# Causal attention: how the mask reaches the maxima and the probabilities

## The chip, the cores and the metric

The kernel runs on one core of a Trainium2 chip. The metric is the time of one execution on the device in microseconds (us). The core has five engines that run their own instruction queues and meet through semaphores: TensorE (PE; its weight loads are shown as PEld), VectorE (DVE), ScalarE (ACT), GpSimd (POOL) and SyncE (SP). Matrix products land in PSUM, which the kernel uses as eight banks of 128 x 512 values; all else lies in SBUF.

## The reference

Two decoder layers work on x of 1024 rows by 128. Each has a self attention, a cross attention to a context of 6404 rows and a mixture of experts, each ahead of which x is normalised. The change touches the first of these alone, the causal self attention of layer 0 with 16 heads of 8 columns:

```python
scores = jnp.einsum('bhqd,bhkd->bhqk', q, k) / jnp.sqrt(jnp.asarray(HEAD_DIM, dtype=x.dtype))
causal = jnp.tril(jnp.ones((s, s), dtype=bool))
scores = jnp.where(causal[None, None], scores, -jnp.inf)
probs = jax.nn.softmax(scores, axis=-1)
out = jnp.einsum('bhqk,bhkd->bhqd', probs, v)
```

All is in fp32, and the kernel keeps that accuracy by splitting queries and keys into three bf16 parts.

## The kernel before

`small_heads` (from line 141) computes both the causal attention (name `att0`, `causal` is true) and the cross attention of layer 0 (`att1`, without a mask). The cross attention runs through the same lines with other sizes, and so a line of it shows up in the trace in both stages; what is new or removed concerns `att0` only.

The work is cut into 16 units: 8 pairs of heads times two halves of 512 queries. For each unit two passes go over the scores.

- *Maxima.* An item ("m", n, c, qt, w) is a product of 128 queries with w keys for both heads of the pair (two banks, L450), of which VectorE takes the maximum over the keys (L647, one instruction per bank). In the first half of the queries (an even unit) four items have 128, 256, 384 and 512 keys. In the second half (an odd unit) four items have 512 keys each, all of them allowed, and four more reach 128 to 512 keys further. An item whose last 128 keys hold the diagonal is called diagonal here; there are eight in a pair of heads. When all items of a unit are in, L659 collects the maxima, TensorE turns them (an item "t", L462), and ScalarE writes their negatives into a spare row of the queries (L572), so that the second pass's products come out with the maximum taken off.
- *Probabilities.* A step holds two tiles of 128 keys. TensorE forms the scores with keys on the partitions and 512 queries in the columns (`score`, L489), ScalarE takes the exponentials into `prob` (L605), and TensorE sums the values with them (`weigh`, L515). An even unit has two steps, an odd one four. Tiles on the diagonal start at the first column that a query may see (`first_column`).

The mask is a matrix product in both passes: after the scores of a diagonal item, a product of an identity (`identb`) with `by_query` adds -1e30 above the diagonal in the same bank (L456); in `score` a product with `by_key` does the same (L495).

The order is written out ahead (`plan`). After the scores of step j come half of the items due in it, then the weighted sum of step j-1, then the other half. Items run some way ahead of the steps (`lead`). Of the eight banks four hold scores, one the weighted sums (`PV`), and three go round among the items; an item of two banks thus waits until VectorE has freed a bank of the item before it. The engines' queues are in order, so an item that waits holds up all that stands behind it on TensorE.

POOL sets up the mask's matrices at the kernel's start (L1783 to L1801), clears the stage's own tiles, and copies each pair's values into place (`stage_values`, L374). After four of these copies it clears, piece by piece, tiles of the cross attention that comes next (`spare`, which is `clear_cross`, L1740).

Of the kernel before, what the change touches and what calls it, by code (L numbers as in the profile page):

```python
# [140 lines left out]
def small_heads(nc, name, PS, ident, fold, keysT, krows, nkeys, wk, wv, qsrcT, wq, bq, kparts, qparts, Vall, Kst, Qm, Qs,  # L141
# [9 lines left out]

    scale = 1.0 / float(np.sqrt(DH))
# [132 lines left out]

    with ExitStack() as stack:
# [9 lines left out]
        top_piece = m.sb("top_piece", [P, 2, 2 * QT, NCH])  # L296
# [16 lines left out]
        scored, exped, pv_done = m.sem("scored"), m.sem("exped"), m.sem("pv_done")  # L313
        out_copied, out_turned, inverted = m.sem("out_copied"), m.sem("out_turned"), m.sem("inverted")
# [43 lines left out]
        def _(pool):  # L358
# [10 lines left out]
            pool.wait_ge(cleared, 1 if clear is None else 1 + CLEARS)  # L369

# [36 lines left out]
        def _(pe):  # L407
# [25 lines left out]
            def take(item):  # L433
# [4 lines left out]
                if item[0] == "m":  # L438
                    c, qt, w = item[2:]
                    if qt == 0 and c == 0:  # L440
                        pe.wait_ge(qm_loaded[g % 2], (g // 2 + 1) * LOADS)
                        if g >= 1:
                            pe.wait_ge(k_loaded[g % 2], (g // 2 + g % 2) * LOADS)
                    if qt == 0 and g == 0 and c % PIECE == 0:
                        pe.wait_ge(first_loaded[c // PIECE], LOADS)
                    at = n % HALVES * HALF + qt * P
                    diagonal = causal and c * HALF + w == at + P
                    for s in range(2):
                        rows = slice(64 * s, 64 * s + STRIP)
                        i = pe.matmul(PS[:, banks[item][s], 0:w], Qm[rows, g % 2, a, at:at + P],  # L450
                                      Kst[rows, g % 2, a, c * HALF:c * HALF + w], start=True, stop=True,
                                      tile_position=(64 * s, 0))
                    if diagonal:
                        identb, by_query, _ = masks
                        for s in range(2):
                            i = pe.matmul(PS[:, banks[item][s], w - P:w], identb[:, :], by_query[:, :], start=False,  # L456
                                          stop=True, skip_group_check=True)
                    i.then_inc(max_scored, 1)
                elif item[0] == "t":
                    pe.wait_ge(top_ready, n + 1)  # L460
                    for qt in range(QT):
                        i = pe.transpose(PS[:, banks[item][0], qt * P:(qt + 1) * P], top[:, qt, :], ident[:, :])  # L462
                    i.then_inc(top_turned, 1)
                else:
                    pe.wait_ge(out_copied, n + 1)
                    for qt in range(QT):
                        i = pe.matmul(PS[:, banks[item][0], qt * 64:(qt + 1) * 64], heads_out[:, qt * P:(qt + 1) * P],
                                      fold, start=True, stop=True)
                    i.then_inc(out_turned, 1)

            def score(j, par):
# [13 lines left out]
                diagonal = kt * P - n % HALVES * HALF  # L485
                masked = causal and diagonal >= 0
# [5 lines left out]
                if masked:  # L492
                    identb, _, by_key = masks
                    for s in range(2):
                        i = pe.matmul(PS[:, 2 * (e % 2) + s, lo:diagonal + P], identb[:, :],  # L495
                                      by_key[:, HALF - P - diagonal + lo:HALF], start=False, stop=True,
                                      skip_group_check=True)
                i.then_inc(scored, 1)

            def weigh(j):  # L500
# [3 lines left out]
                pe.wait_ge(exped, number(j, len(kts) - 1) + 1)  # L504
                if i == 0:
# [108 lines left out]
        def _(dve):  # L614
# [25 lines left out]
            def take(item):  # L640
                n = item[1]
                if item[0] == "m":
                    c, qt, w = item[2:]
                    dve.wait_ge(max_scored, maximum_number[item] + 1)
                    for s in range(2):
                        if not is_copied(item, s):
# [6 lines left out]
                    if maximum_number[item] + 1 == ends[n]:  # L653
                        dve.wait_ge(dve_freed, dve_of_unit[n])
                        if not causal:
# [1052 lines left out]
def decoder(nc, A, out):  # L1708
    with ExitStack() as stack:
# [14 lines left out]
        with ExitStack() as s_cross:  # L1724
# [15 lines left out]
            def clear_cross(pool, u):  # L1740

                if u <= 2:
                    s = u - 1
                    set_row(pool, Kcross, s, slice(0, NCTX), ONES2, cross_cleared)
                    pool.wait_ge(cross_cleared, 2 * s + 1)
                    set_row(pool, Kcross, s, slice(NCTX, NPAD), 0.0, cross_cleared)
                    pool.wait_ge(cross_cleared, 2 * s + 2)
                elif u == 3:
                    for s in range(2):
                        set_row(pool, Qmcross, s, slice(0, T), 0.0, cross_cleared)  # L1750
                        pool.wait_ge(cross_cleared, 5 + s)
                elif u == 4:
                    pool.memset(Vcross[:, :, :, :, :], 0.0).then_inc(cross_cleared, 1)
                    pool.wait_ge(cross_cleared, 7)

            with ExitStack() as s0:
# [6 lines left out]
                identb = a.sb("identb", [P, P], BF16)  # L1763
                by_query, by_key = a.sb("by_query", [P, P], BF16), a.sb("by_key", [P, 2 * HALF - P], BF16)
                with ExitStack() as s1:
# [16 lines left out]
                    def _(pool):  # L1782
                        pool.memset(ident[:, :], 0.0).then_inc(set_, 1)  # L1783
                        pool.memset(identb[:, :], 0.0).then_inc(set_, 1)
                        pool.memset(by_query[:, :], 0.0).then_inc(set_, 1)
                        pool.memset(by_key[:, :], 0.0).then_inc(set_, 1)
                        pool.memset(ones[:, :], 1.0).then_inc(set_, 1)
                        pool.wait_ge(set_, 5)
                        for t in (ident, identb):
                            pool.affine_select(out=t[:, :], in_=t[:, :], compare_op=ALU.not_equal, fill=1.0, base=0,  # L1790
                                               pattern=[[-1, P]], channel_multiplier=1).then_inc(made, 1)
# [4 lines left out]
                        pool.affine_select(out=by_query[:, :], in_=by_query[:, :], compare_op=ALU.is_ge, fill=MASKED,  # L1796
                                           base=0, pattern=[[-1, P]], channel_multiplier=1).then_inc(made, 1)

                        pool.affine_select(out=by_key[:, :], in_=by_key[:, :], compare_op=ALU.is_ge, fill=MASKED,
                                           base=-(HALF - P), pattern=[[1, 2 * HALF - P]],  # L1800
                                           channel_multiplier=-1).then_inc(made, 1)  # L1801

                def clear_self(pool, done):
                    for s in range(2):
# [8 lines left out]
                            kparts0, qparts0, Vall, Kstack, Qmax, Qscore, Vst, O, (identb, by_query, by_key),  # L1813
# [105 lines left out]
```

## Time and profile before

| what | value |
|---|---|
| time, median of 3 runs | 4169.25 us (4164.22 to 4173.83) |
| profiled execution: time / span | 4169.31 / 4167.0 us |
| mean granted TensorE clock | 0.938 of full |
| busy in the whole span: PE, DVE, ACT, POOL | 3681.0, 2697.0, 2113.2, 2452.4 us |
| causal attention, first score to last output | 42.5 to 267.5 us |
| cross attention of layer 0 and what lies around it | to about 1470 us |

Busy times overlap; they tell how full an engine is, not what ends a stage. The granted clock is the share of TensorE's pulses that were let through: 0.50 is 1.2 GHz and 1.00 is 2.4 GHz. Rows of the timeline merge instructions of one kind that follow each other: their length runs from the first start to the last end, and what stands in brackets is the time that the engine was idle before them and what ended it.

### The profile page before, as it was taken

The page shows a single profiled execution, that of the slowest core. Times are in us where ns is not written, and L with a number is a line of the kernel's source. Part 1 is how long each engine was busy: PE and PEld are TensorE (multiplying, and loading weights), DVE is VectorE, ACT ScalarE, POOL GpSimd, SP SyncE. Part 2 cuts the span into 40 slices and gives each one's busy share as a digit, 9 for nine tenths or more (in the row PEclk, how much of TensorE's full clock was granted, in tenths as well). Part 3 has the DMA queues.
Part 4 walks back from the last instruction along what each step waited for, and adds up shares of the span by engine and source line. Part 5 has one row for each costly group of instructions (what it writes and reads, how often), then busy time and mean ns, then how long its engine had stood idle before and what let it go on. Part 6 is the DMA issues. An engine that isn't in the chain of part 4 may idle for free. (4 is left out here: it accounts for less than half of the span.)

```text
span 4167.0 us, 57041 instructions
## 1 busy us (share of the span) xinstructions
PE 3681.0 (88%) x21368; PEld 1516.9 (36%) x21368; DVE 2697.0 (65%) x4163; ACT 2113.2 (51%) x2503; POOL 2452.4 (59%) x1245
## 2 busy tenths in 40 slices
PE   5875888888888889868999999999999999999699
PEld 2341222222222143433444444444444444444343
DVE  4547888888888423566676666667666667674232
ACT  2442888888888923434444444444444444444221
POOL 2205656656565300424787888878888888889700
PEclk6785999999999979868999999999999999999889
DMA  2013002002000010420010100110110011011100
GB/s 72 24 38 82 1 1 33 1 1 33 1 1 1 1 44 0 181 93 13 25 29 26 30 28 27 29 28 27 28 30 28 26 29 29 25 31 31 64 12 5
DMA packets 74152, 126.07 MB, mean 30 GB/s; under 512 B 10509, under 2 KB 26459, under 8 KB 73211
## 3 DMA queue, kind: packets, MB, share of 16 engines
q1 hardware_dynamic: 73308, 121.25, 10.3%
q8 instruction: 176, 2.88, 0.3%
q10 hardware_dynamic: 576, 1.18, 0.1%
q14 instruction: 92, 0.75, 0.1%
HBM read 87.76 MB, written 34.64 MB: 29 GB/s over the span
## 5 line engine op out<-in xcount | busy, mean ns | idle before, releaser
L1111 POOL TENSOR_TENSOR att_total<-att_total,att_prob 128x1024 f32<-128x1024 f32 x608 | 1569.5, 2581 | 342.9 <-ACT att_prob L1337 291.5
L1337 ACT ACTIVATE att_prob<-PS 128x1024 f32<-128x1024 f32 x816 | 791.6, 1021 | 1007.5 <-PE PS L1244 1003.6
L1380 DVE TENSOR_REDUCE att_top_piece<-PS 128x1 f32<-128x512 f32 (+1 forms) x1586 | 988.7, 665 | 349.1 <-PE PS L1186 339.4
L647 DVE TENSOR_REDUCE att_top_piece<-PS 128x1 f32<-128x512 f32 (+4 forms) x1680 | 1021.0, 651 | 235.4 <-PE PS L450 140.6
L605 ACT ACTIVATE att_prob<-PS 128x1024 f32<-128x1024 f32 (+2 forms) x912 | 863.8, 1004 | 187.7 <-PE PS L489 151.6
L1257 PE MATMUL PS<-att_prob,att_vals 128*64 128x512 f32 x3264 | 792.8, 606 | 3.7 <-issue 2.5
L450 PE MATMUL PS<-cross_Kstack,cross_Qmax 49*128 49x512 bf16 (+1 forms) x1664 | 330.3, 391 | 186.7 <-DVE att_top_piece L647 166.1
L515 PE MATMUL PS<-att_prob,cross_Vst 128*32 128x512 f32 x3264 | 443.8, 606 | 0.5 <-ACT att_prob L605 0.2
L382 POOL TENSOR_TENSOR att_stage<-att_stage,att_run 128x512 f32<-128x512 f32 x160 | 203.8, 1274 | 400.0 <-ACT att_stage L586 398.7
L1186 PE MATMUL PS<-att_k_hi,att_q_hi 64*128 64x512 f32 (+1 forms) x1664 | 382.1, 458 | 64.5 <-DVE att_top_piece L1380 63.6
L450 PEld LDWEIGHTS PS<-cross_Kstack,cross_Qmax 49*128 49x128 bf16 x1664 | 92.8, 93 | 685.3 <-DVE att_top_piece L647 517.3
L1231 PE MATMUL PS<-att_q_hi,att_k_hi 64*128 64x512 f32 x1632 | 328.8, 397 | 1.1 <-ACT att_prob L1337 1.1
L1231 PE MATMUL PS<-att_q_hi,att_k_lo 64*128 64x512 f32 x1632 | 324.9, 392 | 0.0
L1231 PE MATMUL PS<-att_q_lo,att_k_hi 64*128 64x512 f32 x1632 | 324.2, 391 | 0.0
L1257 PEld LDWEIGHTS PS<-att_prob,att_vals 128*64 128x64 f32 x3264 | 197.7, 136 | 336.3 <-issue 329.2
L1186 PEld LDWEIGHTS PS<-att_k_hi,att_q_hi 64*128 64x128 f32 x1664 | 164.4, 189 | 427.3 <-issue 276.3
L489 PE MATMUL PS<-cross_Qscore,cross_Kstack 49*128 49x512 bf16 x1632 | 258.0, 379 | 19.5 <-ACT att_prob L605 14.8
L1429 DVE TENSOR_TENSOR k_xn<-k_xn,att_prob 128x1024 f32<-128x1024 f32 x160 | 209.6, 1310 | 58.4 <-ACT att_prob L1337 58.4
L384 POOL TENSOR_SCALAR att_stage<-att_stage 128x512 f32<-128x512 f32 x160 | 237.4, 1484 | 14.0
L386 POOL TENSOR_TENSOR att_run<-att_run,att_stage 128x512 f32<-128x512 f32 x160 | 204.2, 1276 | 13.4
L1244 PE MATMUL PS<-att_minus_max,att_key_ones 32*128 32x512 f32 x1632 | 207.9, 498 | 0.0
L1394 DVE TENSOR_TENSOR att_k_lo<-PS,att_k_hi 128x512 fp32r<-128x512 f32 (+1 forms) x104 | 70.9, 682 | 202.1 <-ACT att_k_hi L1319 202.1
(250 smaller groups left out, 3320.3 us busy)
## 6 DMA issues: line engine op xcount, KB each, us to landing
att_vals<-values SPq DMA_DIRECT2D x192, 256.0 KB, 2.6
values<-mla_stage SPq DMA_DIRECT2D x24, 1024.0 KB, 4.2
f_w<-in_f_w SPq DMA_DIRECT2D x40, 256.0 KB, 5.3
cross_Kstack<-kparts SPq DMA_DIRECT2D x36, 204.0 KB
kparts<-att_prob SPq DMA_DIRECT2D x42, 128.0 KB, 1.8
att_vals<-values SPq DMA_DIRECT2D x16, 192.0 KB, 2.3
k_ctxT<-in_ctxT SPq DMA_DIRECT2D x1, 2448.0 KB
qparts<-att_prob SPq DMA_DIRECT2D x12, 128.0 KB, 1.8
```

The source lines that it names most:

```text
L384: pool.tensor_scalar(now, now, 0.0, None, ALU.max).then_inc(tile_ahead, 1)
L450: i = pe.matmul(PS[:, banks[item][s], 0:w], Qm[rows, g % 2, a, at:at + P], Kst[rows, g % 2, a, c * HALF:c * HALF + w], start=True, stop=Tr ...
L489: i = pe.matmul(PS[:, 2 * (e % 2) + s, lo:HALF], Kst[rows, g % 2, a, kt * P:(kt + 1) * P], Qs[rows, g % 2, a, n % HALVES * HALF + lo:(n % ...
L515: ins = pe.matmul(PS[r:r + 32, PV, lo:HALF], Vst[:, u % 2, kt, s, :], prob[:, j % RING, par, s, lo:HALF], start=(i == 0), stop=(kt + 2 >= ...
L605: act.activation(prob[:, j % RING, par, :, lo:HALF], PS[:, 2 * (e % 2):2 * (e % 2) + 2, lo:HALF], ACT.Exp, scale=scale).then_inc(exped, 1)
L647: dve.tensor_reduce(top_piece[:, n % 2, s * QT + qt, c:c + 1], PS[:, banks[item][s], 0:w], AX, ALU.max).then_inc(dve_freed, 1)
L1111: pool.tensor_tensor(so_far, so_far, prob[0:rows, j % RING, :, :], ALU.add).then_inc(summed, 1)
L1186: ins = pe.matmul(PS[:, bank_of(item, s), 0:w], q_hi[strip(s), n % QBUFS, qt * P:(qt + 1) * P], k_hi[strip(s), p % 2, c * HALF:c * HALF + ...
L1231: pe.matmul(PS[:, b + s, :], k[strip(s), p % 2, keys], q[strip(s), n % QBUFS, :], start=start, stop=False, tile_position=(s * DH2, 0))
L1257: i = pe.matmul(PS[strip(s), PV, :], vals[:, value_slot(n, kt // 4), kt % 4, strip(s)], prob[:, j % RING, s, :], start=(kt == 0), stop=(kt ...
L1337: act.activation(prob[:, j % RING, :, :].rearrange("p a b -> p (a b)"), PSf[:, b:b + 2 * HALF], ACT.Exp, scale=scale).then_inc(exped, 1)
L1380: dve.tensor_reduce(top_piece[:, n % 2, s * QT + qt, c:c + 1], PS[:, bank_of(item, s), 0:w], AX, ALU.max).then_inc(dve_freed, 1)
```

## The change

The two kinds of mask products go, and with them `identb`, `by_query` and `by_key`. A single fp32 tile `mask` (0 where a key is allowed, -1e30 above the diagonal) is made at the start.

- *Maxima.* For a diagonal item of more than 128 keys VectorE takes the maximum of the first w-128 columns as before. For the last 128 it adds `mask` and takes the maximum in one operation (`tensor_tensor_reduce`), which also writes the masked scores into a scratch tile `masked_scores`. The result goes to a further column of `top_piece`. A new semaphore `reduced` counts the shorter maxima, and a wait keeps two uses of a half of the scratch tile apart.
- *Probabilities.* The scores above the diagonal stay as they are, ScalarE takes their exponentials, and POOL sets them to zero in place (`affine_select`), for both heads of a tile at once. A new semaphore `masked` counts these, and `weigh` waits for it.
- *Clears.* `clear_cross` runs as a whole before the first copy of values, and no longer in pieces between copies.

```diff
+    masked_items = [item for item in maxima if causal and item[2] * HALF + item[4] == item[1] % HALVES * HALF +
+                    (item[3] + 1) * P]
...
+            if spare is not None:
+                spare(pool)
...
+                for par, kt in enumerate(steps[j][1]):
+                    diagonal = kt * P - n % HALVES * HALF
+                    if causal and diagonal >= 0:
+                        lo = first_column(n, kt, par, i)
+                        pool.wait_ge(exped, number(j, par) + 1)
+                        block_ = prob[:, j % RING, par, :, lo:diagonal + P]
+                        pool.affine_select(out=block_, in_=block_, compare_op=ALU.is_ge, fill=0.0, base=lo - diagonal,
+                                           pattern=[[0, 2], [1, diagonal + P - lo]],
+                                           channel_multiplier=-1).then_inc(masked, 1)
                 if n % HALVES == 0 and i == 1 and 1 <= u and u + 1 < PAIRS:
                     stage_values(u + 1)
-                    if spare is not None:
-                        pool.wait_ge(staged, u + 2)
-                        spare(pool, u)
...
-                    if diagonal:
-                        identb, by_query, _ = masks
-                        for s in range(2):
-                            i = pe.matmul(PS[:, banks[item][s], w - P:w], identb[:, :], by_query[:, :], start=False,
-                                          stop=True, skip_group_check=True)
...
-                if masked:
-                    identb, _, by_key = masks
-                    for s in range(2):
-                        i = pe.matmul(PS[:, 2 * (e % 2) + s, lo:diagonal + P], identb[:, :],
-                                      by_key[:, HALF - P - diagonal + lo:HALF], start=False, stop=True,
-                                      skip_group_check=True)
...
                 pe.wait_ge(exped, number(j, len(kts) - 1) + 1)
+                if masked_up_to[j]:
+                    pe.wait_ge(masked, masked_up_to[j])
...
+                        if diagonal:
+                            if w > P:
+                                dve.tensor_reduce(top_piece[:, n % 2, s * QT + qt, c:c + 1],
+                                                  PS[:, banks[item][s], 0:w - P], AX, ALU.max).then_inc(reduced, 1)
+                            if masked_number[item] >= 1:
+                                dve.wait_ge(dve_freed, freed[masked_items[masked_number[item] - 1], s][1])
+                            dve.tensor_tensor_reduce(out=masked_scores[:, s, :], in0=PS[:, banks[item][s], w - P:w],
+                                                     in1=masks[:, :], scale=1.0, scalar=MASKED, op0=ALU.add, op1=ALU.max,
+                                                     accum_out=top_piece[:, n % 2, s * QT + qt, NCH:NCH + 1]
+                                                     ).then_inc(dve_freed, 1)
```

On VectorE, the first four items of the program and the maximum over them; each bank is one instruction before (`top_piece` holds the maxima, `PS` is PSUM):

```order
L618 TENSOR_TENSOR att_prob<-att_prob 128x512 x2
L647 TENSOR_REDUCE att_top_piece<-PS 128x1 x8
L659 TENSOR_REDUCE att_top<-att_top_piece 128x2x4
L647 TENSOR_REDUCE att_top_piece<-PS 128x1 x16
```

The same place now, its first two items; the row named ISA with `masked_scores` adds the mask and reduces, the ISA row behind it writes the maximum out:

```order
L632 TENSOR_TENSOR att_prob<-att_prob 128x512 x2
L668 ISA att_masked_scores,att_top_piece<-PS,self_mask 128x128
L668 ISA att_top_piece 128x1
L668 ISA att_masked_scores,att_top_piece<-PS,self_mask 128x128
L668 ISA att_top_piece 128x1
L663 TENSOR_REDUCE att_top_piece<-PS 128x1
L668 ISA att_masked_scores,att_top_piece<-PS,self_mask 128x128
L668 ISA att_top_piece 128x1
```

An item of 128 keys takes four instructions in place of two, a wider diagonal item six; items without the diagonal are as they were.

On TensorE, two scores on the diagonal, an item and the weighted sum behind them in the second unit of the first pair, before:

```order
L489 MATMUL PS<-self_Qscore,self_Kstack 128x512 [waits att0_exped]
L489 MATMUL PS<-self_Qscore,self_Kstack 128x512
L495 MATMUL PS<-self_by_key,self_identb 128x128 x2
L489 MATMUL PS<-self_Qscore,self_Kstack 128x384 [waits att0_exped]
L489 MATMUL PS<-self_Qscore,self_Kstack 128x384
L495 MATMUL PS<-self_by_key,self_identb 128x128 x2
L450 MATMUL PS<-self_Kstack,self_Qmax 128x128 [waits att0_qm_loaded1,att0_k_loaded1,att0_dve_freed]
L450 MATMUL PS<-self_Kstack,self_Qmax 128x128
L456 MATMUL PS<-self_by_query,self_identb 128x128 x2
L515 MATMUL PS<-att_prob,self_Vst 32x512 [waits att0_exped]
```

The same place now:

```order
L507 MATMUL PS<-self_Qscore,self_Kstack 128x512 [waits att0_exped]
L507 MATMUL PS<-self_Qscore,self_Kstack 128x512
L507 MATMUL PS<-self_Qscore,self_Kstack 128x384 [waits att0_exped]
L507 MATMUL PS<-self_Qscore,self_Kstack 128x384
L475 MATMUL PS<-self_Kstack,self_Qmax 128x128 [waits att0_qm_loaded1,att0_k_loaded1,att0_dve_freed]
L475 MATMUL PS<-self_Kstack,self_Qmax 128x128
L529 MATMUL PS<-att_prob,self_Vst 32x512 [waits att0_masked,att0_exped]
```

The three pairs of mask products are gone, the rest stands in the same order, and the weighted sum has a second semaphore to wait for.

On POOL, from the last clear of the stage's own tiles on, before:

```order
L1809 MEMSET self_Vst 128x1024
L374 COPY self_Vst<-self_Vall 128x16x9 x3
L1738 MEMSET cross_Kstack 1x4x3202
L1738 MEMSET cross_Kstack 1x4x62
L374 COPY self_Vst<-self_Vall 128x16x9
```

And now:

```order
L1825 MEMSET self_Vst 128x1024
L1766 MEMSET cross_Kstack 1x4x3202
L1766 MEMSET cross_Kstack 1x4x62
L1766 MEMSET cross_Qmax 1x2048
L1766 MEMSET cross_Kstack 1x4x3202
L1766 MEMSET cross_Kstack 1x4x62
L1766 MEMSET cross_Qmax 1x2048
L1777 MEMSET cross_Vst 128x6528
L393 COPY self_Vst<-self_Vall 128x16x9 x2
L426 AFFINE_SELECT att_prob<-att_prob 128x2x128
L426 AFFINE_SELECT att_prob<-att_prob 128x2x256
```

The clears of the cross attention's tiles stand ahead of the first copies, and the selections follow, each behind the exponential that it waits for.

## Rows read from the trace of the kernel before

**Rows 1.** Windows: stretch, length, busy PE, PEld, DVE, ACT, POOL, clock, DMA, GB/s.

```profile
42.50:267.50 225.00, 186.65 (x1216) 73.22 (x1216) 106.97 (x240) 101.48 (x144) 33.18 (x13) 0.74 0.06 17
```

**Rows 2.** Waits from 42.5 to 267.5: total us, times, longest.

```profile
DVE att_top_piece L647 <- PE PS L456: 81.0, 56, 14.7
...
ACT att_prob L605 <- PE PS L495: 35.3, 29, 5.5
...
PE PS L450 <- DVE att_top_piece L647: 26.3, 43, 0.9
```

**Rows 3.** Timeline, a stretch that VectorE paces: start, us, instruction, idle before.

```profile
207.25 0.40 PE L450 MATMUL PS<-self_Kstack,self_Qmax 49*128 49x256 bf16 x2 [0.48 <-DVE att_top_piece L647]
...
207.59 0.39 PE L456 MATMUL PS<-self_by_query,self_identb 128*128 128x128 bf16 x2
...
208.01 0.76 DVE L647 TENSOR_REDUCE att_top_piece<-PS 128x1 f32<-128x256 f32 x2 [0.71 <-PE PS L456]
```

**Rows 4.** Timeline, a stretch that TensorE paces.

```profile
218.28 0.39 PE L489 MATMUL PS<-self_Qscore,self_Kstack 49*128 49x512 bf16 x2
...
218.60 0.28 PE L495 MATMUL PS<-self_by_key,self_identb 128*128 128x128 bf16 x2
...
218.92 1.73 ACT L605 ACTIVATE att_prob<-PS 128x1024 f32<-128x1024 f32 x2 [0.18 <-PE PS L495]
...
221.60 1.05 PE L515 MATMUL PS<-att_prob,self_Vst 128*32 128x512 f32 x8
...
223.23 1.29 DVE L647 TENSOR_REDUCE att_top_piece<-PS 128x1 f32<-128x512 f32 x2 [1.31 <-PE PS L456]
```

**Rows 5.** Groups by form, 42.5 to 267.5: busy us, mean ns, idle before.

```profile
L647 DVE TENSOR_REDUCE att_top_piece<-PS 128x1 f32<-128x512 f32 x96 | 61.4, 686 | 22.3 <-PE PS L456 14.4 <-PE PS L450 7.8
...
L456 PE MATMUL PS<-self_by_query,self_identb 128*128 128x128 bf16 x128 | 22.8, 274 | 0.0
...
L495 PE MATMUL PS<-self_by_key,self_identb 128*128 128x128 bf16 x112 | 17.1, 238 | 0.0
L647 DVE TENSOR_REDUCE att_top_piece<-PS 128x1 f32<-128x384 f32 x32 | 16.4, 553 | 25.5 <-PE PS L456 25.5
...
L647 DVE TENSOR_REDUCE att_top_piece<-PS 128x1 f32<-128x256 f32 x32 | 12.1, 420 | 13.8 <-PE PS L456 13.7
...
L647 DVE TENSOR_REDUCE att_top_piece<-PS 128x1 f32<-128x128 f32 x32 | 7.8, 286 | 27.4 <-PE PS L456 27.3
...
L672 DVE TENSOR_TENSOR k_O<-PS,att_inv 128x64 f32<-128x64 f32 x16 | 3.6, 225 | 0.6
L495 PE MATMUL PS<-self_by_key,self_identb 128*128 128x256 bf16 x16 | 3.4, 294 | 0.0
L667 DVE RECIPROCAL att_inv<-PS 128x8 f32<-128x8 f32 x16 | 3.3, 207 | 40.9 <-PE PS L467 40.9
```

**Rows 6.** Windows of single stretches, columns as in rows 1.

```profile
42.50:91.00 48.50, 36.93 (x182) 13.11 (x182) 26.43 (x58) 13.37 (x19) 0.00 (x0) 0.50 0.09 28
...
186.06:200.13 14.07, 14.07 (x94) 5.32 (x94) 4.22 (x12) 8.68 (x12) 0.00 (x0) 0.74 0.00 1
...
212.78:224.31 11.53, 11.01 (x94) 4.40 (x94) 4.80 (x14) 8.58 (x12) 0.00 (x0) 1.00 0.01 2
```

**Rows 7.** Timeline: POOL's preparations and copies, and the first weighted sum.

```profile
3.16 0.28 POOL L1796 TENSOR_SCALAR_AFFINE_SELECT self_by_query<-self_by_query 128x128 bf16<-128x128 bf16 x1
3.41 0.93 POOL L1799 TENSOR_SCALAR_AFFINE_SELECT self_by_key<-self_by_key 128x896 bf16<-128x896 bf16 x1
...
6.59 1.22 DVE L107 TENSOR_REDUCE norm_stat<-k_x 128x8 f32<-128x1024 f32 x1 [6.59 <-PEq L58]
...
27.68 1.13 POOL L374 COPY self_Vst<-self_Vall 128x144 f32<-128x144 f32 x2
...
69.42 1.94 PE L515 MATMUL PS<-att_prob,self_Vst 128*32 128x512 f32 x8
```

**Rows 8.** Timeline: the first maxima.

```profile
43.34 3.53 DVE L647 TENSOR_REDUCE att_top_piece<-PS 128x1 f32<-128x128 f32 x8 [14.71 <-PE PS L456]
```

More of the change, by code:

```diff
@@ L284, in first_column @@
         return 0 if not causal or at < 0 or (par == 1 and i == 0) else at
+    masked_items = [item for item in maxima if causal and item[2] * HALF + item[4] == item[1] % HALVES * HALF +
+                    (item[3] + 1) * P]
+    masked_number = {item: i for i, item in enumerate(masked_items)}
+    reduced_up_to = [2 * len([i for i in masked_items if i[1] <= n and i[4] > P]) for n in range(UNITS)]
+    masked_up_to, count = [], 0
+    for n, kts in steps:
+        count += len([kt for kt in kts if causal and kt * P >= n % HALVES * HALF])
+        masked_up_to.append(count)
     with ExitStack() as stack:
@@ L295, in small_heads @@
             stage, run = m.sb("stage", [P, STAGE, HALF]), m.sb("run", [P, HALF])
-        top_piece = m.sb("top_piece", [P, 2, 2 * QT, NCH])
+        top_piece = m.sb("top_piece", [P, 2, 2 * QT, NCH + causal])
+        if causal:
+            masked_scores = m.sb("masked_scores", [P, 2, P])
         top = m.sb("top", [P, QT, P])
@@ L446, in take @@
                     at = n % HALVES * HALF + qt * P
-                    diagonal = causal and c * HALF + w == at + P
                     for s in range(2):
@@ L644, in take @@
                     dve.wait_ge(max_scored, maximum_number[item] + 1)
+                    diagonal = causal and c * HALF + w == n % HALVES * HALF + (qt + 1) * P
                     for s in range(2):
-                        if not is_copied(item, s):
+                        if diagonal:
[8 more added lines that the diff above has]
+                                                     ).then_inc(dve_freed, 1)
+                        elif not is_copied(item, s):
                             dve.tensor_reduce(top_piece[:, n % 2, s * QT + qt, c:c + 1], PS[:, banks[item][s], 0:w], AX,
@@ L654, in take @@
                         dve.wait_ge(dve_freed, dve_of_unit[n])
+                        if causal:
+                            dve.wait_ge(reduced, reduced_up_to[n])
                         if not causal:
@@ L1783, in _ @@
                         pool.memset(ident[:, :], 0.0).then_inc(set_, 1)
-                        pool.memset(identb[:, :], 0.0).then_inc(set_, 1)
-                        pool.memset(by_query[:, :], 0.0).then_inc(set_, 1)
-                        pool.memset(by_key[:, :], 0.0).then_inc(set_, 1)
+                        pool.memset(mask[:, :], 0.0).then_inc(set_, 1)
                         pool.memset(ones[:, :], 1.0).then_inc(set_, 1)
[L1788 to L1791, printed above, removed]
+                        pool.wait_ge(set_, 3)
+                        pool.affine_select(out=ident[:, :], in_=ident[:, :], compare_op=ALU.not_equal, fill=1.0, base=0,
+                                           pattern=[[-1, P]], channel_multiplier=1).then_inc(made, 1)
+                        pool.affine_select(out=mask[:, :], in_=mask[:, :], compare_op=ALU.is_ge, fill=MASKED, base=0,
+                                           pattern=[[-1, P]], channel_multiplier=1).then_inc(made, 1)
                         pool.wait_ge(made, 1)
                         pool.tensor_tensor(fold, ident[:, 0:64], ident[:, 64:128], ALU.add).then_inc(made, 1)
[L1796 to L1801, printed above, removed]
                 def clear_self(pool, done):
```

28 lines of the change are left out of this document (11 added, 17 removed).

## The prediction

> **What bounds the kernel now.** I read the windows by stage first, then the waits of the one stage that the diff touches, then its timeline in order of time. The span of the profiled execution is 4167.0 us, its own time 4169.31 us, so 2.3 us lie around the span; the median of the runs is 4169.25 us, the same. The causal stage, from its first score to its last output, is 225.0 us of this, 5.4% [rows 1]. Nothing else of the kernel changes, so the sum is made there. In it TensorE is busy 186.7 us, VectorE 107.0, ScalarE 101.5 and POOL 33.2, and the granted clock is 0.74 of full on average: the stage lies partly at 1.2 and partly at 2.4 GHz.
>
> The waits tell that no engine bounds it alone. VectorE waited 81.0 us for the mask products of its maxima (L456), ScalarE 35.3 us for the mask products of its scores (L495), and TensorE 26.3 us in 43 places for banks that VectorE had yet to free [rows 2]. The timeline shows where each holds. The stage repeats seven times from one pair of heads to the next, and each repeat has two halves:
> - *The half that VectorE paces.* The 512-wide items of the next unit and its four diagonal items come one behind the other. An item starts when VectorE has freed the bank of an earlier one: the 256-wide product at 207.25 waited 0.48 us for that, its mask followed at 207.59, and VectorE's two maxima stood idle for 0.71 us until the mask had landed [rows 3].
> - *The half that TensorE paces.* At 218.28 to 221.60 scores, masks and weighted sums stand without a gap, and VectorE waits 1.31 us before the diagonal 512-wide maximum [rows 4].
>
> **What goes.** 128 matmuls at L456 and 112 + 16 at L495, 22.8 + 17.1 + 3.4 = 43.3 us of busy time [rows 5], which overlaps with the neighbours. What a pair of them delays is read from ends: at 1.2 GHz the mask pair ends at 207.98 and the product ahead of it at 207.65, 0.33 us [rows 3]; at 2.4 GHz 218.88 against 218.67, 0.21 us [rows 4]. 128 pairs are thus 27 to 42 us of TensorE's queue.
>
> **What comes on VectorE.** A diagonal bank was one maximum over w columns. Now it is a maximum over w-128 (none for w = 128), then an instruction that adds the mask to 128 columns and takes their maximum, then one that writes the result out. 128 banks get the two new instructions, 96 of them keep a shorter maximum. The maxima cost 0.133 us per 128 columns (0.686 - 0.553) and 0.153 us besides [rows 5]; started back to back each is 0.04 us less than its duration (0.76 / 2 = 0.38 for 256 columns [rows 3] against 0.420). So a 128-wide maximum occupies 0.245 us. No row shows the new pair. The addition reads PSUM and SBUF as L672 does, which takes 0.225 us for 64 columns; 64 more at the maxima's rate make 0.29. The write-out lies between nothing and the smallest operation that reads PSUM, the reciprocal's 0.207 [rows 5]; I take the middle, 0.10. Together c = 0.39 us a bank. The lower end is 0.245 (like the 128-wide maximum, write-out free); the upper end 0.89, the duration of a full 512-wide maximum (0.686) with a whole reciprocal. At c = 0.39 a wide bank is held 0.39 - 0.133 = 0.257 us longer and a 128-wide one 0.145 longer: 96 x 0.257 + 32 x 0.145 = 29 us more on VectorE, 107 becoming 136 of 225.
>
> The Trainium skill's page "VectorE: DVE Perf Modes" has a rule against this in its section "Rules for kernel authors": do not fuse for speed, keep the count of instructions low. The fixed 0.153 us per maximum above agrees. The table in the same page's section "The TRN2 errata — SBUF-src ops pay a fixed extra latency per instruction" gives 120 cycles plus the columns at 0.96 GHz for a PSUM source, 0.26 us for the addition. With the same 0.10 behind it c would be an estimated 0.36, and the sum below 2 us lower.
>
> **What comes on POOL.** 64 selections over 2 x 128 columns (8 of them 2 x 256), each behind its exponential, and the weighted sum of that step waits for it. POOL selected 128 columns in 0.28 us and 896 in 0.93 [rows 7], 0.85 ns a column, so 256 cost 0.39 and 512 0.61. If the repeat of the pattern counts as a second instruction they cost 0.56; if its price is nothing, 0.28. Behind the waiting sum TensorE has the rest of the step's items and the next scores, for which ScalarE waits. Behind a selection POOL has only the next one and, once a pair, a copy of values. Ahead of the sum stand the next step's two scores, which wait for the same exponential; the last of them, without its mask, ends some 0.3 us after the exponential (0.39 long in rows 4, in a queue), so with two hand-overs of about 0.15 the sum waits some 0.35 us where TensorE is at 2.4 GHz, and little at 1.2.
>
> The clears for the next attention move ahead of the first copy of values: they are POOL's 33.2 us in the stage but for small copies [rows 1]. The first two copies started at 27.68 and took 1.13, so they are done by 62 and the first selections by 63. The first weighted sum began at 69.42 [rows 7]: 6 us of cover, and a cover lost would cost what the clears run over it, once. The preparing operations that go ended at 4.34, and VectorE began at 6.59, after the loads [rows 7]. Cost of both: nothing.
>
> **The sum, by place.**
> - *Head.* VectorE's first four diagonal items, 3.53 us from 43.34, stand ahead of everything [rows 8]. They grow by 2 x (0.145 + 3 x 0.257) = 1.8 us and start a mask earlier, 0.33: +1.5.
> - *VectorE-paced halves*, seven and the piece before the first. Where an item waits for a bank, the mask's 0.33 and the bank's +0.257 nearly cancel. The mask ahead of the weighted sum and that of the last item come off whole, and the two score masks lie under VectorE's time: -0.55 each on TensorE's arrival at the next half, -4.
> - *TensorE-paced halves.* Ten mask pairs stand in each. At 2.4 GHz throughout, the half is 11.53 us; with its first part at 1.2 it is 14.07 [rows 6]. In the fast kind ScalarE and the selections become late next: the diagonal 512-wide item comes 0.7 us earlier instead of 2, its two banks take 0.51 more, so the next half starts 0.2 earlier. In the mixed kind two or three masks more come off at 1.2 GHz: 0.85. In the first one, all at 1.2 [rows 6], about 2.7. By their number, 2 x 0.2 + 3 x 0.85 + 2.7 = -5.6.
> - *Last pair*, which has scores and no items: 12 masks less, but each sum behind its selection: -1.
>
> Together -9 us: 4160 us, its own range 4152 to 4168.
>
> **Rivals.**
> - *The masks come off whole.* If c is near 0.25 and the selections hide, VectorE's and POOL's parts cost nothing and most of the 27 to 42 us goes: about -25, 4144 us. For it: VectorE is idle half the stage. Against it: TensorE's 43 waits for VectorE.
> - *POOL takes the masks' place.* If a selection costs 0.8 us, twice the 0.39, because its pattern repeats for two heads and that of the rows did not, the 0.35 us becomes 0.75 in the 32 steps of the TensorE-paced halves and the last pair: +13, so 4173, no change to be measured. For it: the rows have no repeat. Against it: POOL is otherwise empty.
> - *VectorE becomes the bound, slower.* Place: the diagonal items, where eight banks a pair are held on the path in the VectorE-paced half and two in the other, less two that hide, eight, with eight in the head: 64 banks. Each 0.1 us on c is 6.4 us. It decides from c = 0.53, where the -9 is gone; at the upper end of 0.89 it is 64 x 0.5 = +32 on the sum, 4192 us.
> - *The clock falls more.* The granted clock was 0.50 for the first 48.5 us although TensorE was busy 36.9 of them [rows 6], and with fewer products TensorE does less. If every TensorE-paced half ran like the mixed or the slow kind, at 2.5 to 5 us each for six, that is +15 to +30 on the sum: about 4183. The Trainium skill's page "TensorE: Matmul & The Clock Gate", section "A second HAM failure mode: psum-queue depth-cycling", tells of this: short idle gaps between groups of products, for banks, make the clock swing. The trace agrees so far as the mean of 0.74 goes.
>
> **How the numbers follow.** What a measurement here can tell from no change is 0.2%, 8.3 us: below 4161 is faster, above 4177.6 slower. The forecast has 0.55, of which 0.30 lies below 4161. The rivals in their order: 0.13, 0.13, 0.10, 0.09. Faster is 0.30 + 0.13 = 0.43; slower is 0.08 each from the last two and 0.02 from POOL, 0.18; 0.39 is left for no change. The range of 4145 to 4180 leaves out half of the first rival and most of the last two, 0.2.
>
> **What would show it.** Right: the two new VectorE instructions together near 0.39 us a bank; VectorE near 136 us in the stage; the stage near 216 us; no wait of TensorE for POOL at 1.2 GHz and short ones at 2.4; the head 1.5 us longer. Wrong: TensorE waiting longer for VectorE than the 26.3 us by more than 15; waits for selections over 15 us in total; or low-clock stretches that add up to over 117 us, which is what a mean of 0.74 between 0.5 and 1 makes of 225.

## The result and the profile after

The changed kernel takes 4162.5 us (median of 20 runs, 4159.35 to 4171.59), the kernel before 4171.69 us in the same runs (20, 4163.8 to 4177.15). The ratio is 0.9985, 95% interval 0.9979 to 0.9992: 6 us, less than the 0.2% that the prediction counts as faster (the means lie 6.3 us apart, the medians 9.2, as 8 of the 20 times of the changed kernel lie at 4166 and above). The forecast was 4160, 9 us less than before. The steps behind it did not come out that way: one stretch gained more than forecast, another lost 7 us where 1 us of gain stood in the sum.

The profiled execution of after took 4171.59 us with a span of 4169.8, more than that of before. The reason lies behind the stage: the causal attention itself ended 6.0 us earlier, at 261.62 against 267.65, and later code, which is the same in both, took 8.8 us more. So the stage is compared, and not the two spans.

Windows of after, the stage (columns as in [rows 1]):

```profile
42.50:261.60 219.10, 165.71 (x960) 60.65 (x961) 113.21 (x464) 100.31 (x144) 45.76 (x76) 0.66 0.06 19
```

Against [rows 1] TensorE is busy 21 us less, VectorE only 6 us more, and the granted clock is 0.66 instead of 0.74. A clock of 0.66 over 219.1 us is 2 x 0.34 x 219.1 = 149 us at 1.2 GHz, where it was 117.

Groups by form of after, VectorE and POOL (columns as in [rows 5]):

```profile
L668 DVE CUSTOM_DVE_ANT_0 att_masked_scores<-PS,self_mask 128x128 f32<-128x128 f32 x128 | 34.9, 282 | 25.8 <-PE PS L475 25.8
...
L668 DVE DVE_READ_ACCUMULATOR2_ANT att_top_piece<- 128x1 f32 x128 | 10.7, 83 | 0.0
L663 DVE TENSOR_REDUCE att_top_piece<-PS 128x1 f32<-128x128 f32 x32 | 9.2, 289 | 7.8 <-PE PS L475 7.8
...
L426 POOL TENSOR_SCALAR_AFFINE_SELECT att_prob<-att_prob 128x256 f32<-128x256 f32 x56 | 22.0, 406 | 165.4 <-ACT att_prob L619 165.0
...
L426 POOL TENSOR_SCALAR_AFFINE_SELECT att_prob<-att_prob 128x512 f32<-128x512 f32 x8 | 5.0, 619 | 3.6 <-ACT att_prob L619 3.6
```

Timeline of after, VectorE at the start of the stage, which answers to [rows 8]:

```profile
44.60 0.29 DVE L668 CUSTOM_DVE_ANT_0 att_masked_scores<-PS,self_mask 128x128 f32<-128x128 f32 x1 [15.70 <-PE PS L475]
44.81 0.08 DVE L668 DVE_READ_ACCUMULATOR2_ANT att_top_piece<- 128x1 f32 x1
44.81 0.29 DVE L668 CUSTOM_DVE_ANT_0 att_masked_scores<-PS,self_mask 128x128 f32<-128x128 f32 x1
45.02 0.08 DVE L668 DVE_READ_ACCUMULATOR2_ANT att_top_piece<- 128x1 f32 x1
45.02 0.29 DVE L663 TENSOR_REDUCE att_top_piece<-PS 128x1 f32<-128x128 f32 x1
45.23 0.28 DVE L668 CUSTOM_DVE_ANT_0 att_masked_scores<-PS,self_mask 128x128 f32<-128x128 f32 x1
```

Read the starts: 44.60, 44.81, 45.02, 45.23. The mask instruction lasts 0.28 us but the next one starts 0.21 behind it, and the read starts together with the next instruction. So c, the time that the new pair of instructions adds to a bank, is 0.21 us; the sum had 0.39.

Waits of after, 42.5 to 261.6 (columns as in [rows 2]):

```profile
ACT att_prob L619 <- PE PS L507: 74.1, 29, 7.2
...
PE PS L475 <- DVE att_top_piece L673: 18.7, 26, 1.1
...
PE PS L475 <- DVE att_top_piece L668: 16.4, 26, 0.9
...
PE PS L529 <- POOL att_prob L426: 0.8, 2, 0.5
```

TensorE waits 35.1 us for VectorE (26.3 in [rows 2]) and 0.8 us for selections. Where, then, did the gain go? The column of maxima that ends each unit (the small TENSOR_REDUCE into `att_top`) cuts the stage: the first one is at 46.9 in before and 48.4 in after, the last one at 237.1 and 224.0. From first to last it took 190.2 us and takes 175.6: 14.6 us less. From the last one to the output's transposes it took 30.6 and takes 37.6: 7 us more. This stretch has scores and no items, and 12 pairs of mask products went from it: it is what the prediction calls the last pair, though it also holds the second half of the pair before. Windows of it, before and then after (the clock is the third number from the end):

```profile
237.07:267.65 30.58, 26.40 (x196) 11.59 (x197) 2.33 (x11) 18.69 (x26) 0.00 (x0) 0.88 0.00 1
```

```profile
224.01:261.62 37.61, 32.85 (x172) 12.61 (x173) 2.34 (x11) 18.68 (x26) 4.95 (x12) 0.61 0.00 0
```

With 24 products fewer TensorE is busy 6.4 us longer, and idle 0.6 us longer: nearly all of the 7 us is products that run slower. TensorE turns finished sums five times in this stretch (L467, now L487), which cuts it into pieces. Timeline of before, then of after:

```profile
238.27 1.81 PE L467 MATMUL PS<-cross_fold,att_heads_out 128*128 128x64 f32 x8
...
244.90 1.11 PE L467 MATMUL PS<-cross_fold,att_heads_out 128*128 128x64 f32 x8
...
253.93 1.10 PE L467 MATMUL PS<-cross_fold,att_heads_out 128*128 128x64 f32 x8
...
258.92 1.11 PE L467 MATMUL PS<-cross_fold,att_heads_out 128*128 128x64 f32 x8
...
265.09 1.08 PE L467 MATMUL PS<-cross_fold,att_heads_out 128*128 128x64 f32 x8 [0.82 <-ACT att_heads_out L592]
```

```profile
225.22 1.80 PE L487 MATMUL PS<-cross_fold,att_heads_out 128*128 128x64 f32 x8
...
232.15 1.97 PE L487 MATMUL PS<-cross_fold,att_heads_out 128*128 128x64 f32 x8
...
243.85 1.97 PE L487 MATMUL PS<-cross_fold,att_heads_out 128*128 128x64 f32 x8
...
250.95 1.97 PE L487 MATMUL PS<-cross_fold,att_heads_out 128*128 128x64 f32 x8
...
259.03 1.08 PE L487 MATMUL PS<-cross_fold,att_heads_out 128*128 128x64 f32 x8 [0.81 <-ACT att_heads_out L606]
```

Eight equal products take 1.11 us in before from 244.90 on, and 1.97 in after up to 250.95: the clock shows in the length of a row. The pieces between were 6.63, 9.03, 4.99, 6.17 and are 6.93, 11.70, 7.10, 8.08. Windows of the second and third piece, before and then after:

```profile
244.90:253.93 9.03, 8.55 (x77) 3.31 (x73) 0.43 (x2) 5.81 (x10) 0.00 (x0) 1.00 0.00 0
253.93:258.92 4.99, 3.97 (x37) 1.62 (x33) 0.43 (x2) 3.52 (x5) 0.00 (x0) 1.00 0.01 3
```

```profile
232.15:243.85 11.70, 10.22 (x60) 3.12 (x56) 0.43 (x2) 5.79 (x9) 3.37 (x8) 0.65 0.01 1
243.85:250.95 7.10, 6.95 (x35) 2.55 (x32) 0.43 (x2) 4.26 (x5) 0.00 (x0) 0.50 0.00 0
```

The theory to test: the masks' removal is cheap on VectorE and POOL, but the clock falls and takes back part of it, the last pair above all (clock theory). The rival: the selections stand in the way of the sums (POOL theory). Runs more than 1.5% above the fastest of their kernel count as slow, and the differences between kernels given below are between medians without them.

### The profile page after: what moved, and what is told of

Same layout as the page of the kernel before. It is cut to its first block and busy times, and to the rows that moved or that the text cites. A ratio compares the mean times of both kernels' runs of the same rounds, so it can differ in the third digit from the quotient of the medians.

```text
span 4169.8 us, 56870 instructions
## 1 busy us (share of the span) xinstructions
PE 3669.2 (88%) x21112; PEld 1509.4 (36%) x21112; DVE 2702.5 (65%) x4387; ACT 2112.1 (51%) x2503; POOL 2476.1 (59%) x1305
## 3 DMA queue, kind: packets, MB, share of 16 engines
q1 hardware_dynamic: 73308, 121.25, 10.2%
## 5 line engine op out<-in xcount | busy, mean ns | idle before, releaser
L1408 DVE TENSOR_REDUCE att_top_piece<-PS 128x1 f32<-128x512 f32 (+1 forms) x1586 | 988.2, 665 | 350.9 <-PE PS L1214 341.3
L673 DVE TENSOR_REDUCE att_top_piece<-PS 128x1 f32<-128x512 f32 (+1 forms) x1552 | 963.7, 664 | 155.4 <-PE PS L475 141.5
## 6 DMA issues: line engine op xcount, KB each, us to landing
cross_Kstack<-kparts SPq DMA_DIRECT2D x36, 204.0 KB
```

Of the source, the lines that this page charges most:

```text
L673: dve.tensor_reduce(top_piece[:, n % 2, s * QT + qt, c:c + 1], PS[:, banks[item][s], 0:w], AX, ALU.max).then_inc(dve_freed, 1)
L1408: dve.tensor_reduce(top_piece[:, n % 2, s * QT + qt, c:c + 1], PS[:, bank_of(item, s), 0:w], AX, ALU.max).then_inc(dve_freed, 1)
```

## The experiments

The whole kernels spread by 12 to 13 us from run to run, so all kernels but the last end behind the stage's output projection. "Main" is from the first column of maxima to the last, "last pair" from there to the transposes, both from the one profiled run, whose time stands ahead of them; the clock is its mean from 42.5 to the transposes. The kernel before, run whole beside each group of experiments, took 4169.4, 4169.8 and 4173.2 us, so the groups compare to about 0.1%.

| kernel | median of all runs (range) | median of the runs up to 1.5% above the fastest (count) | profiled run | main | last pair | clock |
|---|---|---|---|---|---|---|
| s_before | 281.79 (279.39 to 286.88) | 281.0 (4 of 6) | 279.4 | 186.2 | 30.6 | 0.76 |
| s_after | 273.07 (272.18 to 274.49) | 273.1 (4 of 4) | 272.8 | 174.2 | 37.6 | 0.67 |
| s_maxima_only | 270.71 (270.20 to 271.56) | 270.7 (4 of 4) | 270.2 | 177.6 | 30.8 | 0.72 |
| s_select_only | 288.28 (284.29 to 292.26) | 287.0 (3 of 6) | 291.7 | 191.4 | 37.7 | 0.64 |
| s_score_zeros | 274.24 (272.55 to 280.12) | 273.4 (4 of 6) | 280.1 | 182.9 | 35.9 | 0.69 |
| s_nomask_score | 267.53 (266.93 to 275.04) | 267.5 (5 of 6) | 267.5 | 173.7 | 33.7 | 0.73 |
| s_no_mask_max | 264.94 (258.78 to 272.85) | 259.4 (2 of 6) | 272.9 | 174.6 | 37.6 | 0.65 |
| s_filler | 259.00 (256.35 to 261.31) | 257.0 (3 of 6) | 257.0 | 162.0 | 34.0 | 0.85 |
| s_tail_filler | 271.52 (269.13 to 272.58) | 271.5 (4 of 4) | 272.0 | 174.8 | 35.3 | 0.69 |
| s_nomask_filler | 257.82 (252.02 to 261.45) | 252.0 (1 of 6) | 252.0 | 159.0 | 31.4 | 0.88 |
| s_before_filler | 291.99 (285.78 to 295.11) | 286.7 (2 of 6) | 285.8 | 183.7 | 38.2 | 0.78 |

**The two short kernels.**

```diff
-        experts(nc, "f0", PS, ident, xn, xnT, x, A, ones_row, False)
-
-        layernorm(nc, "norm3", x, xn, xnT, ident, PS)
...
```

> The kernel before, ended behind the output projection of the causal attention (everything later is left out), so that the stage of 225.0 us is most of the time and the later stages add no spread. The profile of the whole kernel has the next layer norm at 275.19 us; with the store of x some 280 us. All theories expect the same stage as in the whole kernel: about 225 us, some 116 us of it at 1.2 GHz, TensorE waiting 26 us for VectorE. It is the measure for the other short kernels.

> The changed kernel, ended at the same place. Clock theory (the new VectorE pair is cheap, 0.21 us a bank, but with fewer products the clock is granted less, and that takes most of it back): 5 to 7 us under the short kernel before, 135 to 150 us at 1.2 GHz against 116. Rival (the 147 us of low clock in the one profile was chance; the later stages hid a larger gain): 10 to 20 us under it, low clock near 116 us.

The change is worth 7.9 us here, between the two theories' numbers for it, with the clock as the clock theory has it (0.67 over 216.5 us is 143 us at 1.2 GHz). The first products started at 43.93 in s_before and at 42.90 in s_after, the other way round than in the whole kernels (42.58 and 44.12): the later start of after is spread of the loads that they wait for, and nothing points at the moved clears.

**Each part alone.** Against the changed kernel, first without the selection, then without the masked maxima:

```diff
-                        pool.affine_select(out=block_, in_=block_, compare_op=ALU.is_ge, fill=0.0, base=lo - diagonal,
...
+                        i = pe.matmul(PS[:, 2 * (e % 2) + s, lo:diagonal + P], identb[:, :],
+                                      by_key[:, HALF - P - diagonal + lo:HALF], start=False, stop=True,
```

```diff
-                            dve.tensor_tensor_reduce(out=masked_scores[:, s, :], in0=PS[:, banks[item][s], w - P:w],
...
+                            i = pe.matmul(PS[:, banks[item][s], w - P:w], identb[:, :], by_query[:, :], start=False,
```

> Ended at the same place; VectorE adds the mask to the maxima as in the changed kernel, the scores keep their 64 pairs of mask products, and POOL selects nothing. If the parts add up: maxima and selections share the 6 us, so 2 to 4 us under the short kernel before. Clock theory: with half of the small products left the clock falls less, so this half alone gains as much as the whole change or more, 5 to 10 us, with 120 to 135 us at 1.2 GHz. If VectorE's new pair costs on the path more than the mask products gave (c over 0.53 us): slower than the short kernel before.

> Ended at the same place; the maxima keep their identity products and VectorE takes plain maxima as in the kernel before, POOL sets the masked probabilities to zero. Parts that add up: 2 to 4 us under the short kernel before. Clock theory: 4 to 8 us, low clock 115 to 130 us. If the selection stands in the way of the weighted sum: TensorE waits for POOL by more than 5 us and the time is no lower.

The maxima alone gain 10.2 us, the selection alone loses 6.1: the parts do not share the gain, the one makes it and the other gives 2.4 us of it back. The last pair takes 30.6 and 30.8 us in the two kernels that keep the score products, 37.6 and 37.7 in the two that select in their place, whatever the maxima do. TensorE waits 2.7 us in all for selections in s_select_only, which explains neither the 7 us there nor the 5.2 in main; its clock of 0.64 makes some 169 us at 1.2 GHz, where the clock theory had 115 to 130. Its profiled run is near its slowest, so of main only this run is known. No kernel here leaves the score products out without selecting, so the runs do not tell these two apart.

**Score products back, with zeros.** Against the changed kernel; here `by_key` is only cleared and holds no mask.

```diff
+                        pool.memset(by_key[:, :], 0.0).then_inc(set_, 1)
...
+                        i = pe.matmul(PS[:, 2 * (e % 2) + s, lo:diagonal + P], identb[:, :],
+                                      by_key[:, HALF - P - diagonal + lo:HALF], start=False, stop=True,
```

> The short changed kernel with the 64 pairs of score products put back, with a matrix of zeros that adds nothing; POOL still selects. The short kernels measured 281.8 us before, 273.1 with the change, 270.7 with its maxima alone and 288.3 with its selection alone, so the selection costs 2.4 us with the maxima and 6.5 alone. Clock theory (the selection itself is hidden; the time lost is TensorE's clock, which the missing score products let fall): these products pay for themselves, 269 to 272 us, low clock near 120 us, like the maxima alone. POOL theory (the weighted sum and the scores behind it wait for the selection): the products come on top of the wait, 274 to 278 us, low clock no longer of interest.

273.4 lies between the two theories' numbers: the same as the change, and 2.7 us over the maxima alone, which have as many products. So putting these products back gains nothing against the change, and the selections cost something beside them. The profiled run (280.12, its slowest) shows TensorE waiting for selections 0.3 us in all. The second piece of its last pair ran wholly at 2.4 GHz, as in s_before. Windows of it, s_before and then s_score_zeros:

```profile
242.29:251.31 9.02, 8.54 (x76) 3.30 (x72) 0.43 (x2) 5.81 (x10) 0.00 (x0) 1.00 0.00 0
```

```profile
237.46:246.84 9.38, 8.61 (x76) 3.33 (x72) 0.43 (x2) 5.79 (x9) 3.35 (x8) 1.00 0.00 0
```

9.38 against 9.02: the selections' own price is 0.36 us in this piece, of the 2.7 that after lost in it. Then the clock fell in this run too, at 251, where that of s_before held; whether it falls in the faster runs isn't shown.

**Extra products.** TensorE gets work that changes nothing, first throughout, then in the last pair alone (`paced` set to False). `masks[1]` and `masks[2]` hold zeros here:

```diff
+                    pe.matmul(PS[:, PV, :], masks[1][:, :], masks[2][:, 0:HALF], start=False, stop=True,
...
+                paced, last = n % HALVES == 0, n // HALVES == PAIRS - 1
...
+                    fill(1 if paced and live else 0)
+                fill(2 if last and live else 0)
```

> The short changed kernel with extra products of zeros, 128 x 128 by 512 columns, in TensorE's queue where it waits for VectorE (one behind each item of the steps with even unit number while the sums' bank is open, two more a step in the last pair); they add zero. Clock theory: the clock is granted longer, low clock under 115 us, and the time falls by 2 to 8 us against 273.1, or stands where the products' own 0.21 to 0.43 us take back what the clock gives. Rival (the clock follows something else, or low clock does not pace the stage): low clock unchanged near 130 us, and the time up by what the products put into the queue, 5 to 15 us.

> The short changed kernel with the extra products of zeros in the last pair of heads alone (two of 512 columns at each of the eight places where the sums' bank is open). From the last column of maxima to the end the short kernel before took 42.9 us, the changed one 49.8, and the changed one with score products of zeros 49.1 in its profiled run. Clock theory (the last pair lost its 7 us because the clock fell again at once): the stretch comes down to 43 to 46 us although some 4 to 6 us of products are added, the whole to 267 to 270 us. POOL theory (the sums stand behind the selections): the products only lengthen TensorE's queue, the stretch stays at 49 to 53 us, the whole at 273 to 277.

With 51 extra products the kernel takes 16.1 us less, more than expected. Windows of the stage, s_after and then s_filler:

```profile
42.50:259.00 216.50, 164.00 (x961) 60.06 (x962) 113.21 (x464) 100.41 (x144) 45.45 (x76) 0.67 0.06 18
```

```profile
42.50:243.00 200.50, 149.03 (x1011) 55.29 (x1012) 112.82 (x464) 100.15 (x144) 45.80 (x76) 0.85 0.07 19
```

There are more matmuls (the trace has 50 of the 51 more), and TensorE's busy time falls by 15 us: 60 us at 1.2 GHz instead of 143. The second piece of the last pair, in s_after and then in s_filler, where it has all its selections and two extra products:

```profile
229.49:241.20 11.71, 10.22 (x60) 3.12 (x57) 0.43 (x2) 5.79 (x9) 3.38 (x8) 0.65 0.01 1
```

```profile
217.84:226.84 9.00, 7.18 (x63) 2.38 (x59) 0.43 (x2) 5.69 (x9) 3.38 (x8) 1.00 0.00 0
```

The same selections at a clock of 1.00 take 9.00 us, as much as this piece took in s_before with its 16 mask products. So the 2.7 us of this piece are the clock's and not the selections'; in the third piece, which has no selection, after stands at 0.50 where before stood at 1.00. In s_tail_filler the clock was up from 238 to 258, yet the last pair fell by 2.3 us only, between the two theories: its first 15.7 us stayed at 1.2 GHz, and its 16 products, of which each further one in a row adds 0.21 us at 2.4 GHz, take an estimated 3.4 themselves.

**Maxima without a mask.** With the score products, with the selections, and with the extra products:

```diff
-                        if diagonal:
...
-                            dve.tensor_tensor_reduce(out=masked_scores[:, s, :], in0=PS[:, banks[item][s], w - P:w],
+                        if not is_copied(item, s):
```

> The short kernel with masked scores by products as before, no selection, and maxima over the whole block with no mask at all: a row's maximum may then come from a later key, still a valid bound to subtract. It leaves out VectorE's 128 mask instructions, their 128 reads and 96 of its shorter maxima. If VectorE's new instructions lie on the path (0.21 us for 64 banks, less the 0.133 for the 128 columns, and the shorter maxima's fixed 0.15): 5 to 10 us under the 270.7 of the maxima alone. If the clock takes what TensorE no longer has to wait for, or VectorE is hidden: 268 to 271 us.

> The short changed kernel with POOL's selections, but maxima over the whole block with no mask. Where VectorE's new instructions are on the path: 5 to 10 us under the 273.1 of the change. Clock theory: TensorE does as little as in the change, so about the same low clock (125 to 140 us) and again 2 to 6 us over the kernel without masks on its maxima that keeps the score products.

> The short changed kernel with the extra products of zeros throughout (259.0 us so far) and maxima with no mask at all, which are valid bounds too; it leaves out VectorE's mask instructions, their reads and 96 shorter maxima. If VectorE paces the half that has the diagonal items once the clock holds: 3 to 8 us under 259.0. If TensorE with its extra products is the bound there: within 1.5 us of 259.0.

VectorE's new instructions cost 3.2 us beside the score products, under the 5 to 10 expected. With selections it is 13.7 us by the one median and 8 by that of all runs, which spread over 14 us; with the extra products 5.0 by a single run and 1.2 by the median of all, so that which of the two forecasts holds there stays open. The two fastest runs of s_no_mask_max had a mean clock of 0.759 and 0.740 over the whole run, its profiled one, the slowest, 0.678, with the main and last pair of s_after: how much of the gain is VectorE's and how much the clock's isn't shown. s_nomask_score tells one thing more: it keeps the score products and selects nothing, and yet the first 15 us of its last pair ran at 1.2 GHz (8 in s_maxima_only), which made it 33.7 us. Long stretches at the low clock there need neither the selections nor the missing score products.

**Extra products in the kernel before.** The same `fill` as above.

> The short kernel before with the same extra products of zeros at the same places. It tells what the change is worth where the clock is held in both. Clock theory: the kernel before has some 104 us of low clock left to win and less room in its queue; 268 to 275 us, so the change is worth 9 to 16 us at a held clock, against 8.7 without. If the extra products help only where the change made room: 281 to 287 us.

It is 5.7 us slower than s_before (10 by all runs): the clock theory's number missed, and the time stands at the upper end of the other's, 281 to 287. The mean clock rose only to 0.78, the main part gained 2.5 us, and in the last pair it was low until 249, which took 7.6 us more. Extra work thus doesn't raise the clock wherever it is put. What decides when it falls stays open; the runs show that it falls at different places in kernels that differ by a few products.

**The best of it, as a whole kernel** (selections, unmasked maxima, extra products).

> The whole kernel, with all that the reference computes: POOL's selections, maxima over the whole block with no mask (valid bounds), and the extra products of zeros throughout. Its short form measured 257.8 us against 281.8 of the short kernel before and 273.1 of the changed one, so if the stage keeps in the whole kernel what it gains in the short one: 24 us under the kernel before and some 15 under the change, a ratio of 0.994, about 4147 us. If later stages or the start of the program give it back (their spread between runs was some 5 us): a ratio of 0.996 to 0.999.

4147.22 us (4142.63 to 4153.75) against 4171.97: ratio 0.9937, interval 0.9924 to 0.9951. It keeps the 24 us, and lies 15 us under the 4162.5 of the change. The clock over its stage of 204.0 us was 0.80.

## Why the prediction was right and wrong

- *What comes on VectorE*: the addition was right (0.282 us for 0.29), the write-out not: the read's 0.083 lies beside the next instruction, and back to back a bank gains 0.21 instead of 0.39, below the lower bound of 0.245, which had the 128-wide maximum's spacing too long as well (0.21 from 45.02 to 45.23). VectorE's busy time grew by 6 us, not 29. By the prediction's own 6.4 us for each 0.1 this step alone was worth 11.5 us more gain. The rule of the Trainium skill that was cited there ("VectorE: DVE Perf Modes", section "Rules for kernel authors": keep the count of operations low) holds in its direction: leaving the new instructions out wins another 3.2 us. But s_maxima_only, which has them all, is 10.2 us faster than s_before.
- *What comes on POOL*: 0.406 and 0.619 us for 0.39 and 0.61. The wait of 0.35 us in each step at 2.4 GHz did not come: 0.8 us in all. The clears ended at 59.4, two copies and the first selections followed from 60.00, and the first sum at 67.30 waited for none of them.
- *Head*: forecast +1.5. VectorE's part took 3.76 us against 3.53, so +0.2; the stage did start 1.5 later, by the loads' spread.
- *VectorE-paced and TensorE-paced halves*: forecast -4 and -5.6, together -9.6; main gave -14.6. The smaller c is worth more than the 5 us of difference; where the rest went isn't shown, but TensorE's waits for VectorE grew to 35.1 us, and some 11 us more of this stretch ran at 1.2 GHz.
- *Last pair*: forecast -1, measured +7. This is the step that failed. It counted twelve pairs of products less and took the clock for granted; the clock went from 0.88 to 0.61 over the stretch, in the second piece from 1.00 to 0.65, in the third from 1.00 to 0.50. Where the clock holds, the term is about right: s_filler's 34.0 us at 0.87 have 19 extra products in them, an estimated 4 us at 0.21 each, which leaves 30 against the 30.6 of s_before.
- *Rivals*: the clock's rival had the mechanism (its sign, low-clock stretches over 117 us, came: 149) but mostly the wrong place: it put 15 to 30 us into the TensorE-paced halves, and of the 32 us more at 1.2 GHz 21 lie in the last pair. The page of the Trainium skill named there, "TensorE: Matmul & The Clock Gate", section "A second HAM failure mode: psum-queue depth-cycling", says that short gaps between groups of products make the clock swing; the 16 us that s_filler won by putting products where TensorE waits for banks agree, the 5.7 us that s_before_filler lost do not. The masks coming off whole had its c (0.25) and not its time.

So the total of -9 came near the measured -6 by luck: two misses cancel, c, too dear, and the last pair, too cheap.

## What to carry to other kernels

When a change takes small products off a stage that swings between two clock levels, compare the granted clock piece by piece, not the count of products: equal rows of before and after (here eight products in 1.11 or 1.97 us) show it at once. Test the parts of a change apart; here one part made the gain and the other gave some back. And price an operation by the spacing of starts, not by its duration: an instruction that lasts 0.28 us and a read of 0.08 cost 0.21 together.

## What the runs showed of the hardware

- VectorE's combined add-and-maximum over 128 columns lasts 0.282 us and appears as two instructions; the second, 0.083 us, starts together with the next one.
- POOL's selection runs over a repeated pattern at the price of its columns: 0.406 us for 2 x 128, 0.619 for 2 x 256.
- 51 products that add zero shortened a stage of 216.5 us by 16 (clock 0.67 to 0.85); the same products in the kernel before lengthened it from 222.5 to 228.1 (0.76 to 0.78).
- A stretch that lost 24 products kept TensorE busy 6.4 us longer, as its clock went from 0.88 to 0.61.
